# Binary convolution block on one core: nine main slots and four passed slots instead of eight and six, and another order of the loads

### Which function is being tuned?

```python
def bconv3x3(x, w):                       # 3x3, padding 1
    return conv(binarize(x), binarize(w))

P = 128
x_act, x_idle = x[:, :P], x[:, P:]
out = hardtanh(bn(bconv3x3(x_act, w1), bn1...) + x_act)
x_idle = x_idle + move0_bias[None, :, None, None]
out = channel_shuffle(concatenate([out, x_idle], axis=1))
x_act2, x_idle2 = out[:, :P], out[:, P:]
out = hardtanh(bn(bconv3x3(x_act2, w2), bn2...) + x_act2)
x_idle2 = x_idle2 + move1_bias[None, :, None, None]
return channel_shuffle(concatenate([out, x_idle2], axis=1))
```

### What does the change do?

The main slots go from eight to nine and the passed slots from six to four, which takes the same room. In each step the main load stands right behind the mixed load, and the passed loads stand behind both. The tables of passed loads and additions are rewritten for four slots: most loads and some additions come at other steps, and the last two are loaded in step 32 instead of 31. VectorE's loop is unrolled by nine images instead of eight (three turns as before), and the last wait counts the stores of each slot anew.

```diff
-MAIN_SLOTS = 8
+MAIN_SLOTS = 9
 HIGH_SLOTS = 2
-PASS_SLOTS = 6
+PASS_SLOTS = 4
 AHEAD = 3
 AHEAD_AT_START = 5
 PASS_AT_START = 4
...
 def high_slot(it, c):
-    return c % HIGH_SLOTS, it * (MAIN_SLOTS // HIGH_SLOTS) + c // HIGH_SLOTS
+    return c % HIGH_SLOTS, c // HIGH_SLOTS
...
-PASS_LOADS = {1: (4, 5), 2: (6,), 3: (7, 8), 4: (9,), 5: (10,), 7: (11,), 8: (12,), 10: (13,), 11: (14,),
-    13: (15,), 15: (16,), 16: (17,), 18: (18,), 19: (19,), 21: (20,), 23: (21,), 24: (22,), 26: (23,),
-    27: (24,), 28: (25,), 29: (26, 27), 30: (28, 29), 31: (30, 31)}
-PASS_ADDS = {1: (0, 1), 2: (2, 3), 3: (4, 5, 6), 4: (7,), 5: (8,), 6: (9,), 7: (10,), 9: (11,), 10: (12,),
-    12: (13,), 13: (14,), 15: (15,), 17: (16,), 18: (17,), 20: (18,), 21: (19,), 23: (20,), 25: (21,),
-    26: (22,), 28: (23,), 29: (24,), 30: (25,), 31: (26, 27), 32: (28, 29), 33: (30, 31)}
+PASS_LOADS = {2: (4, 5), 3: (6, 7), 4: (8,), 5: (9,), 6: (10,), 7: (11,), 9: (12,), 10: (13,), 12: (14,),
+    13: (15,), 15: (16,), 16: (17,), 18: (18,), 19: (19,), 21: (20,), 22: (21,), 24: (22,), 25: (23,),
+    27: (24,), 28: (25,), 29: (26, 27), 30: (28,), 31: (29,), 32: (30, 31)}
+PASS_ADDS = {1: (0, 1), 2: (2, 3), 3: (4, 5), 4: (6,), 5: (7,), 6: (8,), 7: (9,), 8: (10,), 9: (11,),
+    11: (12,), 12: (13,), 14: (14,), 15: (15,), 17: (16,), 18: (17,), 20: (18,), 21: (19,), 23: (20,),
+    24: (21,), 26: (22,), 27: (23,), 29: (24,), 30: (25,), 31: (26, 27), 32: (28, 29), 33: (30, 31)}
...
                 leaving = image(it, c - 1)
                 if leaving is not None:
                     load_mix(it, c - 1)
-                for n in PASS_LOADS.get(c, ()):
-                    load_pass(n)
                 ahead = c + AHEAD_AT_START - 1 if c < MAIN_SLOTS - AHEAD else c + AHEAD
...
                     load_act(it, ahead, reused=ahead >= MAIN_SLOTS)
+                for n in PASS_LOADS.get(c, ()):
+                    load_pass(n)
...
-                sp.wait_ge(main_out[s], 16 * (IMAGES // MAIN_SLOTS + in_halves(IMAGES - MAIN_SLOTS + s)))
+                sp.wait_ge(main_out[s], 16 * sum(1 + in_halves(n) for n in range(s, IMAGES, MAIN_SLOTS)))
```

### What does the profiler show before the change?

How to read it: one execution, slowest core, us unless ns; L and a number is a source line. 1 busy time by engine, 2 the same in 40 slices (tenths; PEclk the granted TensorE clock), 3 DMA queues, 4 the chain that set the end, 5 groups by cost and what they waited for, 6 DMA issues and landing times. The chain is left out here.

```text
span 500.1 us, 6751 instructions
## 1 busy us (share of the span) xinstructions
PE 460.5 (92%) x2628; PEld 254.5 (51%) x2628; DVE 450.2 (90%) x361; ACT 422.1 (84%) x227; POOL 134.6 (27%) x131
## 2 busy tenths in 40 slices
PE   5979799999999999999999999999999999999570
PEld 2445355555555555555555555555555555555330
DVE  4758789999989999999999999999999999899474
ACT  2488969999798989979889989989899989888954
POOL 1011042333322322233332322233332233134220
PEclk9999899999999999999999999999999999999977
DMA  7999999999999999999999999999999999999997
GB/s 304 424 422 424 427 424 428 414 389 408 431 429 420 407 405 409 418 429 378 433 425 399 424 429 389 431 424 425 420 407 427 426 411 427 425 425 425 428 427 323
DMA packets 24428, 206.84 MB, mean 414 GB/s; under 512 B 3296, under 2 KB 3296, under 8 KB 12512
## 3 DMA queue, kind: packets, MB, share of 16 engines
q1 hardware_dynamic: 12352, 103.95, 50.9%
q0 software_dynamic: 7168, 51.38, 24.5%
q10 hardware_dynamic: 4896, 51.38, 24.3%
HBM read 103.95 MB, written 102.76 MB: 413 GB/s over the span
## 5 line engine op out<-in xcount | busy, mean ns | idle before, releaser
L454 PE MATMUL conv<-packed,signs 128*128 128x392 f16 x2304 | 413.1, 335 | 21.6 <-DVE packed L316 11.4
L454 PEld LDWEIGHTS conv<-packed,signs 128*128 128x128 f16 x2304 | 222.5, 98 | 201.5 <-issue 37.3
L633 POOL TENSOR_SCALAR main<-main,t 128x1568 f32<-128x1568 f32 x58 | 94.9, 1636 | 285.0 <-DVE packed L316 279.3
L331 DVE SCALAR_TENSOR_TENSOR main<-conv,t,main 128x1568 f32<-128x1568 f32 x64 | 118.2, 1848 | 5.7 <-PE conv L464 5.2
L323 DVE SCALAR_TENSOR_TENSOR main<-low_conv,t,main 128x1568 f32<-128x1568 f16 x64 | 117.9, 1843 | 4.0 <-ACT low_conv L526 4.0
L526 ACT ACTIVATE low_conv<-conv 128x1568 f16<-128x1568 f32 x64 | 94.1, 1470 | 28.0 <-PE conv L454 27.8
L568 ACT ACTIVATE high<-main,t 128x3136 f32<-128x3136 f32 x32 | 93.1, 2908 | 15.3 <-DVE main L338 15.3
L590 ACT ACTIVATE main<-main,t 128x3136 f32<-128x3136 f32 x30 | 87.0, 2900 | 2.9 <-DVE main L338 2.2
L316 DVE TENSOR_TENSOR packed<-upper,lower 128x1680 f16<-128x1680 f16 x64 | 66.2, 1034 | 7.6 <-issue 0.9
L338 DVE TENSOR_SCALAR main<-main,t 128x3136 f32<-128x3136 f32 (+1 forms) x37 | 67.6, 1828 | 1.4
L534 ACT ACTIVATE upper<-main,t 128x1624 f16<-128x1624 f32 x31 | 50.9, 1641 | 19.3 <-DMA main<-x 18.9
(11 more groups left out here) (43 smaller groups left out, 20.5 us busy)
## 6 DMA issues: line engine op xcount, KB each, us to landing
main<-x SPq DMA_DIRECT2D x31, 1568.0 KB, 13.2
out<-main ACTq DMA_DIRECT2D x30, 1568.0 KB, 12.6
pass<-x SPq DMA_DIRECT2D x32, 784.0 KB, 13.1
main<-x SPq DMA_DIRECT2D x32, 784.0 KB, 10.1
out<-high POOLq DMA_DIRECT2D x32, 784.0 KB, 8.6
out<-pass POOLq DMA_DIRECT2D x32, 784.0 KB, 11.6
out<-main ACTq DMA_DIRECT2D x4, 784.0 KB, 5.2
main<-w SPq DMA_DIRECT2D x2, 576.0 KB, 8.5
```

What stands on the lines that cost most here:

```text
L331: nc.vector.scalar_tensor_tensor(out=x_up, in0=bank_view(buffers(k, n)[0]), scalar=gain[:, k:k + 1], in1=x_up, op0=ALU.mult, op1=ALU.add). ...
L454: ins = nc.tensor.matmul(conv[b][:, chunk * BANK:chunk * BANK + CHUNK], signs[k][:, tap * P:(tap + 1) * P], window[:, :, 0:SIDE], start=(t ...
L633: return nc.gpsimd.tensor_scalar(part, part, high[:, 1:2], low[:, 1:2], ALU.min, ALU.max)
```

### How long did it take before?

| | before |
|---|---|
| median of 3 runs | 503.41 us (503.06 to 505.84) |
| profiled execution | 501.85 us, span 500.1 us |
| PE busy | 460.5 us (92%) |
| DVE busy | 450.2 us (90%) |
| ACT busy | 422.1 us (84%) |
| POOL busy | 134.6 us (27%) |
| DMA moved | 206.84 MB, mean 414 GB/s |
| loads (one queue of SyncE) | 103.95 MB, 50.9% of 16 engines |
| stores of GpSimd's queue, of ScalarE's queue | 51.38 MB each, 24.5% and 24.3% |

### Did it help?

| | before | after |
|---|---|---|
| median of the timed runs | 503.24 us (502.30 to 505.84, 6 runs) | 507.11 us (505.55 to 507.91, 6 runs) |
| profiled execution | 501.85 us, span 500.1 us | 507.27 us, span 505.5 us |

What follows compares the result with a forecast made beforehand. The prediction took DMA traffic to bound the kernel, with a win only in the tail: of 2.9 us at most, less what ScalarE's late passed tiles give back, it counted 1.5 us, so 503.4 - 1.5 = 501.9 us, range 498 to 507.

Steps and rivals of the forecast that it cites:

- waits for main loads shrink and little of it reaches the end: In the steps, ScalarE's 18.9 us and VectorE's 12.7 us of waiting shrink by half or more, nearly all off the path.
- DMA traffic is what bounds the kernel: In the steady stretch all 16 engines are busy, at 386 and 432 GB/s; the change moves no byte of 206.84 MB.
- the tail starts 3 us earlier: In the tail, two passed loads come behind the last mixed load instead of ahead, so the chain may start 3 us earlier.
- the credit of the sum: In the last ten microseconds DMA moves 301 GB/s; against 424 that leaves 2.9 us to win at most.
- what ScalarE gives back: Last two passed loads wait for their slots' stores, ScalarE takes them ahead of the last roundings; net gain counted 1.5 us.
- The case against a gain: Passed tiles with four slots land late, ScalarE stands at its last additions, stores leave about 4 us later: 507.5 us; slower 0.21.
- the four slots that the prediction named: In the last steps, passed tiles land so late because they have four slots; last stores leave about 4 us later.

### Why was the prediction wrong?

The forecast was 501.9 us, a gain of 0.3%, with a range of 498 to 507 us; the changed kernel took 507.11 us, 0.63% more than before.

**The main cause.** The new table gives the loads of the last two passed tiles in step 32 instead of 31. ScalarE takes the bias additions of these tiles in program order in step 33, ahead of its final work on the last images, so it stood there 6.34 and 4.05 us, and the last rounding of the second convolution started at 492.43 instead of 486.88 us. The last store left 5.55 us later in the profiled execution. Three runs carry this: with only those two additions put later in ScalarE's order the changed kernel took 0.998 of the time before (0.9951 to 1.0008); in the kernel before, moving only these two loads from step 31 to 32 gave 1.0091 (1.0057 to 1.0125); and four passed slots with the new tables, without the ninth slot and the new order, gave 1.0075 (1.0041 to 1.011). The tail alone, from the issue of the last mixed load (the 784 KB that make the second convolution's input) to that of the last store, shows it too: 31.4 us before, 37.3 in the changed kernel, 31.6 in it with the two additions later, 37.4 with only the two loads moved by a step, and 39.1 with four passed slots and the new tables.

**Right in part: waits for main loads shrink and little of it reaches the end.** The prediction said that ScalarE's 18.9 us and VectorE's 12.7 us of waiting for loads of main would shrink by half or more and stay off the path. They became 5.4 and 9.5 us, so ScalarE's fell as forecast and VectorE's by a quarter only. The last mixed load was given at 464.19 instead of 464.57 us: 0.4 us reached that point. The reason given, that DMA traffic is what bounds the kernel and stores queue on full engines, is not isolated by any run: from 70 to 425 us the DMA share is 1.01 before and after, but TensorE's records show it busy for 350 of these 355 us and VectorE for 344 before and 342 after. Which of the three sets the pace stays open; that ScalarE, busy for 322 of them, does not is borne out by its 13.5 us of waits that went without a gain there.

**Wrong: the tail starts 3 us earlier.** The prediction took the two passed loads of step 31 for what delayed the last mixed load. They were given at 452.44 and 455.5 us, and the second landed at 468.5, so it was still under way for 4 of the 9.5 us that the mixed load took from its issue at 464.57 to its use. In the changed kernel they stand behind it. One other passed load was given ahead of it, at 454.18 us, and landed at 461.4, before the mixed load was given. With no load left ahead of it, it still took 9.6 us, and VectorE waited 4.61 us for it instead of 4.50. Its 784 KB would take 1.9 us at 424 GB/s; in both kernels it ran beside the stores of two other queues, and in the changed one beside the two passed loads behind it. The Trainium skill, page "DMA: Bandwidth & Descriptors", section "Queues, rings and completion order", says that each DMA engine takes the queues it has work for in turn, a packet at a time. The trace fits that in so far as clearing its own queue ahead of it brought this load no time; it doesn't show the turns. So the credit of the sum, 2.9 us at most, came to nothing but 0.3 us, by which VectorE got the load earlier.

**Mis-sized: what ScalarE gives back.** This is the step that decided the outcome. The prediction saw that ScalarE takes the last two passed tiles in order ahead of the last roundings, but its sum of 1.5 us gained from a credit of 2.9 us leaves only 1.4 us for it. It measured 5.55 us at the last store. The size could have been estimated from the profile before: passed loads took 13.1 us there in the median from issue to landing, so one given at 464.7 us would land near 477.8, and a second behind it later still, while ScalarE came to them at 473.8 us. In the changed kernel the two took 15.1 and 16.4 us. The slack behind is read from the same profile: ScalarE was idle for 2.19 us between the additions and its next bias on main, and for 2.87 us ahead of the last rounding. It stood 10.39 us, came there 0.28 us earlier, and used up the 2.19 us and 2.38 of the 2.87: 10.39 - 0.28 - 2.19 - 2.38 = 5.54 us. The case against a gain, told in the prediction in one sentence with 507.5 us, had ScalarE standing at its last additions, as it came; a loss of over 0.5% was given 0.21. What made the loads late is the step, not the four slots that the prediction named: only the second load waited for its slot, 4.4 us, and with six slots and no such wait the loads given in step 32 cost as much.

**The parts that cancel.** The new order by itself, with eight main slots, costs 1.56% (1.0097 to 1.0215): passed loads stand behind a main load that waits for a store, leave 5.2 us ahead of the next mixed load in a stretch of the middle where it was 13.3, and VectorE waits for mixed loads 21.1 us instead of 12.7. With four passed slots and the new tables it takes the ratio from 1.0075 to 1.0264. The ninth slot takes the main load's wait away. With it the new order gives 1.0063 and the old order 1.0074, which the intervals don't tell apart. So the two together didn't move the time of the changed kernel beyond the noise.

**Open.** DMA was less busy in the tail of the changed kernel (0.75 of the engines between 480 and 490 us, 1.01 before). With the additions later the late loads were still there and the time was back, so this isn't the main cause. What the loads given earlier would bring, with the additions later too, wasn't tried.

### What carries over to other kernels?

A load that moves by one step is judged at its first user on an engine that works in order: take the issue time, add the landing time of such loads in that stretch, compare it with the time at which the engine comes to it, and subtract only the idle time between there and the end that the engine can use up. At the end of this kernel, where no later step evens it out, a stand of 10.4 us cost 5.55 us.

On SyncE a wait in front of a load was passed on to the loads given behind it. Putting the load that waits first cost 1.56%; with a ninth slot, where it no longer waited, the same order cost nothing that the intervals show.

Removing waits of an engine that isn't the full one (here 13.5 us of ScalarE) bought at most 0.4 us up to the tail, while VectorE was busy for 344 of 355 us and TensorE for 350.

### What did the runs show that was not expected?

A small load with no other ahead of it on its queue isn't quick while there is other traffic: in the tail of the changed kernel, 784 KB took 9.6 us to VectorE, five times the 1.9 us that they need at 424 GB/s, about the rate of the full stretches here, and the next two 784 KB loads took 15.1 and 16.4 us. The page "DMA: Bandwidth & Descriptors" of the Trainium skill says in its section "Issuing engines are not separate DMA queues" that transfers started by ScalarE, SyncE or GpSimd run on the same 16 engines. The tail is in line with that, as SyncE's load was this slow beside stores that ScalarE and GpSimd had started; no run takes those stores away.

Giving the last passed load sooner didn't bring it to ScalarE sooner. With four passed slots it waited for its slot and was given 5.0 us behind the last mixed load; with six slots and only the step moved it was given 2.0 us behind it. ScalarE could begin on it 21.3 and 21.4 us behind that mixed load.
